# Moving half of a weight fold one step earlier, ending down units one by one, and giving the raw columns a bank of their own

**Trace summary.** The page is one execution under the profiler, slowest core; times in us unless marked ns, Lnnn a source line. Parts: engine busy times, 40 slices in busy tenths (PEclk is TensorE's granted clock), DMA queues, the critical chain, the costliest instruction groups (busy, mean ns, idle before and its releaser), DMA issues.

```text
span 1744.8 us, 24735 instructions; the slowest of 8 cores (1736.4 to 1744.8 us)
## 1 busy us (share of the span) xinstructions
PE 1690.6 (97%) x8345; PEld 748.7 (43%) x8512; DVE 1009.1 (58%) x1507; ACT 563.4 (32%) x906; POOL 206.8 (12%) x188
## 2 busy tenths in 40 slices
PE   5999999999999999999997999999999999999998
PEld 2444444444444444444444443444444444444443
DVE  5733725517427336255263077778777877777885
ACT  2322213222222222132220156444434353534430
POOL 4000000000000000000011014222222222222000
PEclk9999999999999999999999999999999999999999
DMA  8991002011020010020377720121121212121112
GB/s 175 182 175 62 25 13 73 13 29 69 1 73 25 13 61 25 13 73 13 85 132 141 125 87 25 61 84 62 51 82 45 85 61 85 61 85 61 61 61 115
DMA packets 39243, 120.69 MB, mean 69 GB/s; under 512 B 4304, under 2 KB 12496, under 8 KB 36560
## 3 DMA queue, kind: packets, MB, share of 16 engines
q1 hardware_dynamic: 29904, 83.97, 13.9%
q0 software_dynamic: 9216, 35.14, 12.2%
HBM read 120.67 MB, written 33.55 MB: 88 GB/s over the span
## 4 chain that ended last, share of the span: by engine, by line
PE 92%; DMA 5%; issue 1%; ACT 1%; POOL 0%; DVE 0%; SPq 0%; ACTq 0%; POOLq 0%; DVEq 0%
PE ps L397 25%; PE ps L543 25%; PE ps L497 23%; PE ps L549 12%; PE ps L387 2%; PE ps L528 2%; DMA g<-gout 2%; DMA winT<-w_int 1%; DMA Wi<-wi 1%; PE ps L373 1%; PE ps L451 1%; PE ps L380 1%; DMA xh<-x 1%; PE ps L455 0%; PE ps L443 0%
## 5 line engine op out<-in xcount | busy, mean ns | idle before, releaser
L397 PE MATMUL ps<-xnT_s,Wi 128*128 128x512 bf16 x1999 | 451.7, 381 | 5.4 <-issue 2.2
L543 PE MATMUL ps<-xnTB,W_in 128*128 128x512 bf16 x1989 | 445.5, 379 | 8.9 <-issue 4.6
L497 PE MATMUL ps<-Wo,h 128*128 128x512 bf16 x1999 | 446.5, 379 | 2.6
L397 PEld LDWEIGHTS ps<-xnT_s,Wi 128*128 128x128 bf16 x2048 | 195.7, 98 | 255.6 <-issue 30.7
L543 PEld LDWEIGHTS ps<-xnTB,W_in 128*128 128x128 bf16 x2048 | 194.6, 98 | 257.5 <-issue 32.6
L497 PEld LDWEIGHTS ps<-Wo,h 128*128 128x128 bf16 x2048 | 199.0, 98 | 236.7 <-issue 2.4
L855 ACT ACTIVATE r<-ps 128x1024 bf16<-128x1024 f32 x128 | 130.8, 1023 | 327.7 <-PE ps L387 181.9
L549 PE MATMUL ps<-W_out,ybf 128*128 128x512 bf16 x1015 | 229.2, 379 | 0.5
L694 DVE SCALAR_TENSOR_TENSOR v<-ps,w2r 128x1024 bf16<-128x1024 f32 x128 | 150.8, 1220 | 113.6 <-PE ps L387 113.6
L361 POOL COPY hcar<-hb 128x1 f32<-128x1 f32 x112 | 161.9, 1445 | 437.3 <-DVE hb L804 437.3
L682 DVE TENSOR_TENSOR h<-r,w1r 128x1024 bf16<-128x1024 bf16 x128 | 87.3, 683 | 214.8 <-ACT r L855 214.7
(11 more groups left out here) (85 smaller groups left out, 818.2 us busy)
## 6 DMA issues: line engine op xcount, KB each, us to landing
xo<-x SPq DMA_DIRECT2D x32, 512.0 KB, 3.6
out<-xo SPq DMA_DIRECT2D x32, 512.0 KB, 2.6
xb<-x SPq DMA_DIRECT2D x28, 512.0 KB, 6.8
Wi<-wi POOLq DMA_DIRECT2D x16, 512.0 KB, 37.6
xnT<-xnT_s SPq DMA_DIRECT2D x8, 1024.0 KB, 7.0
Wo<-wo POOLq DMA_DIRECT2D x16, 512.0 KB, 81.9
g<-gout SPq DMA_DIRECT2D x16, 512.0 KB, 4.3
W_in<-w_in POOLq DMA_DIRECT2D x16, 512.0 KB, 7.5
```

The lines of the kernel that those rows point to most:

```text
L397: mm = pe.matmul(bank(4 * (g % 2) + q), Wi[:, c:c + 128], xnT[:, kc * T:(kc + 1) * T], start=(opens and kc == 0), stop=(kc == KC - 1), ski ...
L497: mm = pe.matmul(bank(4 * half + b), h[:, fc * T + b * 128:fc * T + (b + 1) * 128], Wo[:, (32 * half + fc) * 512:(32 * half + fc + 1) * 51 ...
L543: mm = pe.matmul(bank(4 + j % 3), W_in[:, c:c + 128], xnTB[t % 2][:, kc * T:(kc + 1) * T], start=(kc == 0), stop=(kc == KC - 1))
```

**Starting point.**

- time, median of 3 runs (range): 1746.68 us (1746.28 to 1747.05)
- the profiled execution's own time: 1746.66 us
- span of its slowest core (all cores): 1744.8 us (1736.4 to 1744.8)
- mean granted TensorE clock, by core: 0.996 to 0.998
- TensorE busy: 1690.6 us (97%)
- VectorE busy: 1009.1 us (58%)
- ScalarE busy: 563.4 us (32%)
- GpSimd busy: 206.8 us (12%)
- second stage: from about 1000 us to the end

**Reference program.**

```python
xn = _layernorm(x, axis=-1)
# recurrent branch: D_MODEL 1024, D_STATE 64, D_INNER 2048
xz = xn @ W_in
xi, z = jnp.split(xz, 2, axis=-1)
proj = xi @ W_xp                              # 129 columns
delta = jax.nn.softplus(proj[..., :1])
B = proj[..., 1:1 + D_STATE] @ W_B
C = proj[..., 1 + D_STATE:] @ W_C
A_bar = jnp.exp(delta * -jnp.exp(A_log))
h = scan(h[t] = A_bar[t] * h[t-1] + (B * xi)[t])
s = ((C * h + D * xi) * jax.nn.silu(z)) @ W_out
# feed-forward branch: F 4096, 4 experts, top 2
base = jnp.einsum('bsd,fd->bsf', xn, Wi)
hid = jax.nn.relu(base[:, :, None, :] + lora)
g = _silu(einsum('bse,bsed->bsd', w, einsum('bsef,df->bsed', hid, Wo)))
return x + s * g
```

**Patch.**

- Of the eight fold pieces, four now stand in the second half of `down` in the step before the last (banks 0 to 3), and four in the first half of the last (banks 4 to 7). VectorE's copies of the first four stand behind that step's work.
- GpSimd queues the transposed weights of pieces 2 to 5 ahead of all of W_in, and those of 6 and 7 ahead of its last piece.
- In `down`, the last four of 32 passes run unit by unit, so that the four banks end one after the other.
- The raw columns of the next step use bank 6 alone: B and C raw after pair 3, the delta column after pair 4. ScalarE copies the latter to SBUF, and the decay is computed after pair 5. `xz` uses banks 4 and 5, and no longer 6.

```diff
--- before.py
+++ after.py
@@ -32,8 +32,12 @@
 AT_L2 = 4
 AT_TR = (12, 20)
 AT_LOW = 25
-AT_FOLD = 12
 AT_BC0 = 12
+
+
+AT_FOLD6 = {2: 0, 4: 1, 16: 2, 20: 3}
+AT_FOLD7 = {8: 4, 10: 5, 22: 6, 25: 7}
+TAIL = 28
 
 
 def build_program():
@@ -209,6 +213,7 @@
         s_bcm = sem("s_bcm")
         s_dlm = sem("s_dlm")
         s_bcr = sem("s_bcr")
+        s_dlp = sem("s_dlp")
         s_dl = sem("s_dl")
         s_spl = sem("s_spl")
         s_ar = sem("s_ar")
@@ -332,17 +337,19 @@
                 pool.wait_ge(s_xn, NB * NT)
                 load_wint(0)
                 load_wint(1)
+                for kc in range(2, 6):
+                    pool.wait_ge(s_fold, kc - 1)
+                    load_wint(kc)
                 for mc in range(MC):
                     if mc % 2 == 0:
                         pool.wait_ge(s_upq, NG * (NT - 1) + mc // 2 + 1)
-                    if mc == MC - 2:
-                        pool.wait_ge(s_xl[0], 16)
+                    if mc == MC - 1:
+                        for kc in range(6, KC):
+                            pool.wait_ge(s_fold, kc - 1)
+                            load_wint(kc)
                     pool.dma_start(out=W_in[:, mc * 2048:(mc + 1) * 2048], in_=win_d[mc]).then_inc(s_wi[mc], 16)
                 pool.wait_ge(s_tile, 9 * NT)
                 pool.dma_start(out=WBC[:], in_=wbc_d).then_inc(s_wbc, 16)
-                for kc in range(2, KC):
-                    pool.wait_ge(s_fold, kc - 1)
-                    load_wint(kc)
                 pool.wait_ge(s_dn, 8 * (NT - 1) + 4)
                 for i in range(4):
                     pool.dma_start(out=W_out[:, i * 4096:(i + 1) * 4096], in_=wout_d[i]).then_inc(s_wo[i], 16)
@@ -359,7 +366,7 @@
                         if t + 1 < NT:
                             pool.wait_ge(s_hs, n + 1)
                             pool.tensor_copy(hcar[:, mc:mc + 1], hb[n % 2][:, T - 1:T]).then_inc(s_hc, 1)
-                        if mc == 9 and t + 1 < NT:
+                        if mc == 11 and t + 1 < NT:
                             softplus(t + 1)
 
 
@@ -414,6 +421,8 @@
                             pe.wait_ge(s_v2, 16 * t + 2 * (g - 2) + 1)
                         elif t > 0:
                             pe.wait_ge(s_g, 8 * (t - 1) + 4 * g + 4)
+                            if t == NT - 1 and g == 0:
+                                pe.wait_ge(s_fcp, 2 * len(AT_FOLD6))
                         elif g == 1:
                             pe.wait_ge(s_lsb, 1)
                         base(t, g, 0, True)
@@ -437,24 +446,30 @@
                     if kc == 0:
                         pe.wait_ge(s_wxp, 16)
                     pe.wait_ge(s_wit[kc % 2], 16 * (kc // 2 + 1))
-                    if kc >= 4:
-                        pe.wait_ge(s_fcp, 2 * (kc - 3))
                     for i in range(MC):
-                        mm = pe.matmul(bank(4 + kc % 4)[:, 0:129], winT[kc % 2][:, i * 128:(i + 1) * 128],
+                        mm = pe.matmul(bank(kc)[:, 0:129], winT[kc % 2][:, i * 128:(i + 1) * 128],
                                        Wxp[:, i * 129:(i + 1) * 129], start=(i == 0), stop=(i == MC - 1))
                     mm.then_inc(s_fold, 1)
 
-                def raw_bc(t):
+                def raw_bc(t, bk):
 
                     pe.wait_ge(s_xl[t % 2], 16 * (t // 2 + 1))
                     for kc in range(KC):
-                        mm = pe.matmul(bank(0), WproBC[:, kc * 128:(kc + 1) * 128], xnTB[t % 2][:, kc * T:(kc + 1) * T],
+                        mm = pe.matmul(bank(bk), WproBC[:, kc * 128:(kc + 1) * 128], xnTB[t % 2][:, kc * T:(kc + 1) * T],
                                        start=(kc == 0), stop=(kc == KC - 1))
                     mm.then_inc(s_bcm, 1)
+
+                def raw_delta(t, bk):
+
                     for kc in range(KC):
-                        mm = pe.matmul(bank(1), WproD[:, kc * 128:(kc + 1) * 128], xnTB[t % 2][:, kc * T:(kc + 1) * T],
+                        mm = pe.matmul(bank(bk), WproD[:, kc * 128:(kc + 1) * 128], xnTB[t % 2][:, kc * T:(kc + 1) * T],
                                        start=(kc == 0), stop=(kc == KC - 1))
                     mm.then_inc(s_dlm, 1)
+
+                def down_pass(half, fc, b):
+                    return pe.matmul(bank(4 * half + b), h[:, fc * T + b * 128:fc * T + (b + 1) * 128],
+                                     Wo[:, (32 * half + fc) * 512:(32 * half + fc + 1) * 512],
+                                     start=(fc == 0), stop=(fc == 31), skip_group_check=True)
 
                 def down(t):
                     last = t == NT - 1
@@ -481,23 +496,32 @@
                                         transposes(NB * (t + 1) + 3, 7)
                                     if fc == AT_LOW:
                                         low(t + 1, 4)
-                                elif fc >= AT_FOLD and fc % 2 == 0 and (fc - AT_FOLD) // 2 < KC:
-                                    if fc == AT_FOLD:
+                                elif fc in AT_FOLD7:
+
+                                    if AT_FOLD7[fc] == 4:
                                         pe.wait_ge(s_v2, 16 * t + 16)
-                                    fold((fc - AT_FOLD) // 2)
+                                    fold(AT_FOLD7[fc])
                                 if fc % 2 == 0:
-                                    pe.wait_ge(s_h, 16 * t + fc // 2 + 1)
+                                    pe.wait_ge(s_h, 16 * t + fc // 2 + 1 if fc < TAIL else 16 * t + 16)
                             else:
+                                if t == NT - 2 and fc in AT_FOLD6:
+
+                                    if AT_FOLD6[fc] == 0:
+                                        pe.wait_ge(s_g, 8 * t + 4)
+                                    fold(AT_FOLD6[fc])
                                 if fc == AT_BC0 and last:
                                     pe.wait_ge(s_g, 8 * t + 4)
-                                    raw_bc(0)
+                                    raw_bc(0, 0)
+                                    raw_delta(0, 1)
                             if t == 0 and fc % 4 == 0:
                                 pe.wait_ge(s_wo[8 * half + fc // 4], 16)
-                            for b in range(NB):
-                                mm = pe.matmul(bank(4 * half + b), h[:, fc * T + b * 128:fc * T + (b + 1) * 128],
-                                               Wo[:, (32 * half + fc) * 512:(32 * half + fc + 1) * 512],
-                                               start=(fc == 0), stop=(fc == 31), skip_group_check=True)
-                                if fc == 31:
+                            if fc < TAIL:
+                                for b in range(NB):
+                                    down_pass(half, fc, b)
+                            elif fc == TAIL:
+                                for b in range(NB):
+                                    for f in range(TAIL, 32):
+                                        mm = down_pass(half, f, b)
                                     mm.then_inc(s_dn, 1)
 
 
@@ -511,15 +535,13 @@
                     down(t)
 
 
+
                 def bc(t, p):
                     if p == 0:
                         pe.wait_ge(s_bcr, t + 1)
                         if t == 0:
                             pe.wait_ge(s_wbc, 16)
-                            pe.wait_ge(s_dl, 2)
-                    elif p == 5 and t + 1 < NT:
-                        pe.wait_ge(s_bcr, t + 2)
-                        pe.wait_ge(s_dl, 4 * (t + 1) + 2)
+                            pe.wait_ge(s_dlp, 1)
                     if 8 * t + p > 0:
                         pe.wait_ge(s_bce, 4 * (8 * t + p))
                     for i in range(2):
@@ -532,15 +554,15 @@
 
                 def xz(t, mc, k):
                     j = 2 * (MC * t + mc) + k
-                    if j >= 3:
-                        pe.wait_ge(s_xze, j - 2)
+                    if j >= 2:
+                        pe.wait_ge(s_xze, j - 1)
                     else:
                         pe.wait_ge(s_g, 8 * (NT - 1) + 4 + j + 1)
                     if t == 0 and k == 0:
                         pe.wait_ge(s_wi[mc], 32)
                     for kc in range(KC):
                         c = mc * 2048 + k * 1024 + kc * 128
-                        mm = pe.matmul(bank(4 + j % 3), W_in[:, c:c + 128], xnTB[t % 2][:, kc * T:(kc + 1) * T],
+                        mm = pe.matmul(bank(4 + k), W_in[:, c:c + 128], xnTB[t % 2][:, kc * T:(kc + 1) * T],
                                        start=(kc == 0), stop=(kc == KC - 1))
                     mm.then_inc(s_xz, 1)
 
@@ -565,9 +587,14 @@
                         for i in range(2):
                             xz(t, 2 * p + i, 0)
                             xz(t, 2 * p + i, 1)
+                        if p == 3 and t + 1 < NT:
+                            pe.wait_ge(s_dlp, t + 1)
+                            if t == 0:
+                                pe.wait_ge(s_g, 8 * NT)
```

(69 more changed lines are left out.)

**After the run.** Run time went up by 1.4%.

| | before | after |
|---|---|---|
| median time | 1746.87 us | 1772.72 us |
| ratio of the times, 95% interval | | 1.0145 [1.0126, 1.0165] |
| span of core 0, the slowest after | 1742.9 us | 1769.8 us |
| mean granted TensorE clock, by core | 0.996 to 0.998 | 0.987 to 0.992 |
| waits of TensorE for transposed weights, core 0 | 10.9 us | none |

The account below looks back on a forecast made before the run. The prediction took the kernel as bound by TensorE, busy for 97% of the span. From 1746.7 us it took off 13 us of removed waits and added 22.5 us of new ones, giving 1756 us, range 1749 to 1761.

Parts of the forecast that it names:

- The waits of the fold (the product of W_in and W_xp) for its transposed weights go: Last feed-forward step: folds wait 12.5 us for transposed weights queued behind W_in; nearly all of it was expected to go.
- the first-stage part: Folds moved, transposed weights queued ahead, down units ended one by one: a forecast gain of 13 us.
- The 0.5 us forecast for waiting on ScalarE's evictions: Feed-forward step before the last: the fold there waits for ScalarE's evictions and may give back 0.5 us.
- the 1.0 us wait at the start of the recurrent stage: Where the recurrent stage takes over its first banks: ending down units one by one should save about 1 us.
- A wait for ScalarE to free a bank in each step: Pair 6, first x bank: free 7.2 us in, wanted at 4.0; wait 3.2 us in six steps, 6.7 in step 0.
- The chain: Decay on ScalarE after pair 5: table load 1.3 us, Relu 0.5 more, 8.1 to the next xis eviction's end; 9.9 us.
- The sum: Whole kernel: 1746.7 - 13 + 22.5 = 1756 us, with raw columns costing the same passes as before.
- The other side: ScalarE catches up within the pair, its chain overlapping the output group more; only the fold's gain stays, about 1734 us; faster 0.12.

**Why the prediction missed: the waits were priced, the clock behind them was not.**

The main cause of the measured outcome: with two banks for x and z and the whole decay chain on ScalarE after pair 5, TensorE waits 28.6 us in seven places (3.3 us, and 1.0 us at the stage's start, before), and on the slowest core the granted clock falls in each from 2.4 to 1.2 GHz, so that the 16 passes behind it take 5.05 to 6.44 us instead of 3.63, 14.2 us in all. These 24.3 + 14.2 us outweigh the 12.2 us by which the recurrent stage started earlier.

- *The waits of the fold (the product of W_in and W_xp) for its transposed weights go: right.* 13 us were forecast for the first-stage part. Alone, with the second stage left as it was, it took 1732.48 us against 1746.11, a gain of 13.6 us. The close size is partly luck: the forecast left out the slow passes behind the longest of these waits, which went away too. On core 0 they are 2.0 us (4.98 us in place of 3.00 for the 16 fold passes and the 8 of `down` behind them), where the waits themselves are 10.9 us and not the 12.5 of core 4. The 0.5 us forecast for waiting on ScalarE's evictions measured 0.8, and the 1.0 us wait at the start of the recurrent stage went away as forecast.
- *A wait for ScalarE to free a bank in each step: right in place and nearly in size.* Forecast were 3.2 us in six steps and 6.7 us in step 0, 25.9 us in all; measured were 3.57 or 3.58 us in five, 3.92 in one, and 6.83 us in step 0, 28.6 in all. The chain was priced from step 0, where it ran for 9.9 us by that reading; in step 1 it ran from 1132.12 to 1142.4, 10.3 us. GpSimd's addition in it took 1.50 us there, against 1.27 in step 0 of the kernel before.
- *The sum ended there: this step failed.* It let TensorE resume at full rate after a wait and put the slow passes behind it at nothing, without a reason. The term that is missing measured 14.2 us on the slowest core; with it the sum would have been 1770 us, against 1772.72 measured. That idleness is the cause is shown: with passes that nothing reads placed in the wait, the changed kernel took 1758.14 us, about 13 us less, its recurrent stage 762.9 us in place of 777.2, and the group behind the wait 3.61 us. The Trainium skill says the same of another kernel, in "TensorE: Matmul & The Clock Gate", section "HAM oscillation — how this bites in real kernels": there waits for DMA between bursts of matmuls bring the throttle back each time. This trace agrees for core 0, where the clock fell in all seven waits; over the eight cores a slow group followed 47 of 56.
- *The other side, that ScalarE would catch up within the pair and only the gain stay: it did not happen.* The waits are there in all seven steps; the chain has two table loads of 1.28 us and a step over GpSimd in it, and nothing of it overlaps the evictions that TensorE waits for. The Trainium skill ("ScalarE: Activation LUTs", section "What ACT_TABLE_LOAD costs") gives about 1283 ns for the load, and the trace agrees with 1.28 us.

The trace of the kernel before already had the missing term. The timeline of TensorE there, core 4, at the longest of the waits for transposed weights, and the next fold group for comparison:

```profile
949.88 1.89 PE L443 MATMUL ps<-Wxp,winT 128*128 128x129 bf16 x16 [8.31 <-DMA winT<-w_int]
951.56 2.40 PE L497 MATMUL ps<-Wo,h 128*128 128x512 bf16 x7
953.80 1.11 PE L443 MATMUL ps<-Wxp,winT 128*128 128x129 bf16 x16
```

and the windows over it:

```profile
943.00:946.00 3.00, 0.00 (x0) 0.96 0.99 146
946.00:949.00 3.00, 0.00 (x0) 0.50 1.07 194
949.00:952.00 3.00, 2.12 (x18) 0.50 0.30 59
```

The same 16 passes take 1.89 us behind the wait and 1.11 us later. Read as a row of its own, it says that a wait of TensorE has a tail, slow passes behind it. The mean clock of 0.997 hardly shows that, since it is one short event in 1745 us; with seven such events after, the mean of core 0 is 0.987.

Which of the two moves is to blame? Both together. With two banks and the decay where it was the waits came to 14.9 us (six of them 1.60 to 1.88 us with no slow group behind) and the kernel took 1746.01 us; with three banks and the later decay 17.4 us of waits (two of the seven for a bank with slow passes behind them) and 1750.57 us. With both, 28.6 us of waits, on the slowest core all with slow groups, and 1772.72 us.

**What to carry to other kernels.**

Where a kernel is bound by TensorE, price a new wait as the wait plus the slow passes that may stand behind it, and look in the trace before for a wait of similar length to see its tail. A spare PSUM bank and a long detour of the evicting engine are two ends of one budget: here a third bank was worth 1.7 us of slack (waits of 1.84 us with it and 3.57 without it, with the later decay in both), and taking it away in the same change that moved ScalarE's 10 us decay chain gave seven waits of 3.57 us and more, with a tail behind each on the slowest core. A harmless pass in an unavoidable wait can be worth its work: it brought back about 13 us here, though not having the wait is worth more.

**What the runs showed of the hardware that was not expected.**

- The clock's fall is not a fixed price. Behind waits of 3.57 or 3.58 us the group of 16 passes took between 5.10 and 6.44 us, so the tail was 1.5 to 2.8 us for the same wait; behind 6.83 us it took 5.44. Those are of core 0; of the 48 waits of 3.56 to 3.93 us on all cores, nine had no slow group at all, and where this was read, on core 1, the granted clock stayed at 1.00. What decides between them these runs do not show. A kernel's time is that of its slowest core, which here is one with a tail in every step.
- A wait of 2.19 us was followed by a granted clock of 0.51 on three of eight cores, while waits of 3.37 and 3.45 us in another kernel left the passes behind them at full speed on three of eight. Waits of 1.60 to 1.89 us never had a slow group behind them.
- GpSimd's copy of one column took either 0.56 or 2.36 us in the same step, by turns; the cause was not looked for, and TensorE did not wait for it.
